# Token phase: first-layer products in fours on row tiles, one group ahead across tiles, two buffers of the ffn sum

## The diff under test

The operands of the first layer lie four times in the array, and four units make a group on four row tiles. A group is issued ahead of the second-layer products of the group before it, across the border of two steps too. There are eight `h_sb` instead of four, and two `z2` instead of one. The first half of the sum is transposed at unit 18 of its own step instead of unit 2 of the next, the second at unit 2 instead of 5, and `turn_q` comes at unit 25 instead of 28. Some of ScalarE's work moves by one unit. The preparation ahead of the loop is in another order. The normalisations were on VectorE before, and remain there.

```diff
+    WAYS = 4
-    SPAN = TILE + ROWS
+    SPAN = (WAYS - 1) * TILE + ROWS
-        z2, u_sb = sb("z2", [128, TILES, D]), sb("u_sb", [128, TILES, D])
+        z2, u_sb = two(sb, "z2", [128, TILES, D]), sb("u_sb", [128, TILES, D])
-        h_sb = [sb(f"h_sb{i}", [128, 512]) for i in range(4)]
+        h_sb = [sb(f"h_sb{i}", [128, 512]) for i in range(2 * WAYS)]
...
-            def hidden(p, g, u, warm):
-                if u == 0:
+            def hidden(p, g, j, warm):
+                if j == 0:
                     pe.wait_ge(qt_done, g + 1)
-                if warm or u >= 4:
-                    pe.wait_ge(*rectified(g, u - 4))
-                at = slice(TILE * (u % 2), TILE * (u % 2) + ROWS)
-                pe.matmul(ps_h[u % 4][:, :], w1t[at, ...], q_t[p][at, ...], start=True, stop=True).then_inc(h_ready, 1)
+                for k in range(WAYS):
+                    u = WAYS * j + k
+                    if warm or j:
+                        pe.wait_ge(*rectified(g, u - WAYS))
+                    at = slice(TILE * k, TILE * k + ROWS)
+                    pe.matmul(ps_h[k][:, :], w1t[at, ...], q_t[p][at, ...], start=True, stop=True).then_inc(h_ready, 1)
...
             def step(p, g, ahead=True, behind=True, warm=True):      # TensorE
-                for u in range(2):
-                    hidden(p, g, u, warm)
-                for u in range(UNITS):
-                    if u % 2 == 0 and u + 2 < UNITS:
-                        hidden(p, g, u + 2, warm)
-                        hidden(p, g, u + 3, warm)
-                    second(g, u, warm)
-                    if behind and u in (2, 5):
-                        turn_o(g - 1, u // 5, True)
-                    if ahead and u == 28:
-                        turn_q(g + 1, True)
+                for j in range(UNITS // WAYS):
+                    if j + 1 < UNITS // WAYS:
+                        hidden(p, g, j + 1, warm)
+                    elif ahead:
+                        hidden(1 - p, g + 1, 0, True)
+                    for u in range(WAYS * j, WAYS * j + WAYS):
+                        second(g, u, warm)
+                        if behind and u == 2:
+                            turn_o(g - 1, 1, True)
+                        if u == 18:
+                            turn_o(g, 0, warm)
+                        if ahead and u == 25:
+                            turn_q(g + 1, True)
...
             def rectify(g, u, warm):                                 # ScalarE
                 act.wait_ge(h_ready, UNITS * g + u + 1)
-                if warm or u >= 4:
-                    act.wait_ge(h_used, UNITS * g + u - 3)
-                nc.scalar.activation(h_sb[u % 4][:, :], ps_h[u % 4][:, :], ACT.Relu).then_inc(h_act, 1)
+                if warm or u >= 2 * WAYS:
+                    act.wait_ge(h_used, UNITS * g + u - 2 * WAYS + 1)
+                nc.scalar.activation(h_sb[u % (2 * WAYS)][:, :], ps_h[u % WAYS][:, :], ACT.Relu).then_inc(h_act, 1)
...
-                    if u == 2 and behind:
+                    if u == 3 and behind:
                         o_out(g - 1, 1, True) ...
-                    if u == 18:
+                    if u == 19:
                         o_out(g, 0, warm)
-                    if behind and u == 27:
+                    if behind and u == 28:
                         root(3, g - 1)
-                    if ahead and u == 30:
+                    if ahead and u == 31:
                         q_out(1 - p, g + 1)
...
-                pair = q_pack[:, :, 0:2 * TILE].rearrange("p r (n k) -> p r n k", n=2)
-                new = q_sm[:, 3].unsqueeze(2).to_broadcast([128, TILES, 2, Q])
+                tiles = q_pack[:, :, :].rearrange("p r (n k) -> p r n k", n=WAYS)
+                new = q_sm[:, 3].unsqueeze(2).to_broadcast([128, TILES, WAYS, Q])
...
             def add_ffn(p, g, h, warm):
                 dve.wait_ge(o_turned, 2 * g + h + 1)
                 if warm and h == 0:
                     dve.wait_ge(sum_stored, 16 * g)
-                    dve.wait_ge(u_done, g)
...
             first, n_first = chain(pre_chain, 0, NPRE)               # VectorE, ahead of the loop
+            link0(dve.memset(eps[:, :], EPS))
             pre_a(0, 0, 0, first)
+            dve.wait_ge(loaded, 16 * NLOAD)
...
             pre_b(0, 0, first)
+            link0(dve.memset(q_pack[:, :, :], 1.0))
...
```

More of the change, by code:

```diff
@@ L578, in token_phase @@
         NLOAD = 5 + 4 + 2
+        NPRE, NPOST = 23, 4
         x_v = x_d.rearrange("(g p r) d -> g p r d", p=128, r=TILES)
@@ L605, in residual, with store @@
                 sp.dma_start(res[:, :, :], grp(x_v, g)).then_inc(res_loaded, 16)
-            def store(g):
+            def store(p, g):
                 sp.wait_ge(sum_done, g + 1)
-                sp.dma_start(grp(s_v, g), z2[:, :, :]).then_inc(sum_stored, 16)
+                sp.dma_start(grp(s_v, g), z2[p][:, :, :]).then_inc(sum_stored, 16)
                 sp.wait_ge(u_done, g + 1)
@@ L628, in _ @@
                     load(i + 1 + p, 1 - p, 2 * i + p + 3, True)
-                    store(2 * i + p)
+                    store(p, 2 * i + p)
                     residual(2 * i + p + 1, True)
@@ L632, in _ @@
             for g in range(STEPS - 4, STEPS):
-                store(g)
+                store(g % 2, g)
                 if g + 1 < STEPS:
@@ L643, in residual, with scale2 @@
                 pool.tensor_tensor(res[:, :, :], res[:, :, :], rows[3], ALU.add).then_inc(res_done, 1)
-            def scale2(g):
+            def scale2(p, g):
                 pool.wait_ge(z2_norm, g + 1)
-                pool.tensor_tensor(z2[:, :, :], z2[:, :, :], rows[2], ALU.mult).then_inc(z2_scaled, 1)
+                pool.tensor_tensor(z2[p][:, :, :], z2[p][:, :, :], rows[2], ALU.mult).then_inc(z2_scaled, 1)
                 pool.wait_ge(z2_scaled, g + 1)
                 pool.wait_ge(res_done, g + 1)
-                pool.tensor_tensor(z2[:, :, :], z2[:, :, :], res[:, :, :], ALU.add).then_inc(sum_done, 1)
+                pool.tensor_tensor(z2[p][:, :, :], z2[p][:, :, :], res[:, :, :], ALU.add).then_inc(sum_done, 1)
             pool.wait_ge(loaded, 16 * NLOAD)
             residual(0)
-            with pool.Fori(0, STEPS - 1) as g:
-                scale2(g)
+            for g in range(2):
+                scale2(g, g)
                 residual(g + 1)
-            scale2(STEPS - 1)
+            with pool.Fori(1, STEPS // 2 - 1) as i:
+                for p in range(2):
+                    scale2(p, 2 * i + p)
+                    residual(2 * i + p + 1)
+            scale2(0, STEPS - 2)
+            residual(STEPS - 1)
+            scale2(1, STEPS - 1)
         @block.tensor
@@ L682, in turn_q @@
                 mm.then_inc(q_turned, 1)
-            def hidden(p, g, u, warm):
-                if u == 0:
+            def hidden(p, g, j, warm):
+                if j == 0:
                     pe.wait_ge(qt_done, g + 1)
-                if warm or u >= 4:
-                    pe.wait_ge(*rectified(g, u - 4))
-                at = slice(TILE * (u % 2), TILE * (u % 2) + ROWS)
-                pe.matmul(ps_h[u % 4][:, :], w1t[at, u % CHUNKS, :], q_t[p][at, (u // CHUNKS) * 512:(u // CHUNKS + 1) * 512], start=True, stop=True).then_inc(h_ready, 1)
+                for k in range(WAYS):
[3 more added lines that the diff above has]
+                    at = slice(TILE * k, TILE * k + ROWS)
+                    pe.matmul(ps_h[k][:, :], w1t[at, u % CHUNKS, :], q_t[p][at, (u // CHUNKS) * 512:(u // CHUNKS + 1) * 512], start=True, stop=True).then_inc(h_ready, 1)
             def second(g, u, warm):
@@ L696, in second @@
                     pe.wait_ge(o_done, 2 * g + h - 1)
-                pe.matmul(ps_o[h][:, :], w2t[:, c, :], h_sb[u % 4][:, :], start=(c == 0), stop=(c == CHUNKS - 1)).then_inc(h_used, 1)
+                pe.matmul(ps_o[h][:, :], w2t[:, c, :], h_sb[u % (2 * WAYS)][:, :], start=(c == 0), stop=(c == CHUNKS - 1)).then_inc(h_used, 1)
             def turn_o(g, h, warm):
@@ L707, in step @@
             def step(p, g, ahead=True, behind=True, warm=True):
-                for u in range(2):
-                    hidden(p, g, u, warm)
-                for u in range(UNITS):
-                    if u % 2 == 0 and u + 2 < UNITS:
-                        hidden(p, g, u + 2, warm)
-                        hidden(p, g, u + 3, warm)
-                    second(g, u, warm)
-                    if behind and u in (2, 5):
-                        turn_o(g - 1, u // 5, True)
-                    if ahead and u == 28:
-                        turn_q(g + 1, True)
+                for j in range(UNITS // WAYS):
[11 more added lines that the diff above has]
+                            turn_q(g + 1, True)
             turn_q(0, False)
+            hidden(0, 0, 0, False)
             step(0, 0, behind=False, warm=False)
@@ L727, in _ @@
             step(1, STEPS - 1, ahead=False)
-            for h in range(2):
-                turn_o(STEPS - 1, h, True)
```

(70 more changed lines are left out.)

## The program it belongs to

```python
def _quantum_attn(x, theta):
    a = x.reshape(B, S, 16, 8) + theta
    cp = jnp.cumprod(jnp.cos(a), axis=-1)
    return jnp.concatenate([cp[..., -1:], cp[..., 1:]], axis=-1).reshape(B, S, E)
def _quantum_ffn(x, phi):
    return jnp.cos(phi) * jnp.cos(x[..., :8])
x1 = _layernorm(x + _quantum_attn(x, theta_attn), gamma1, beta1)
q = _quantum_ffn(x1, phi_ffn)                     # 8 numbers a token
h = relu(einsum('bsq,fq->bsf', q, w1) + b1)       # 2048 numbers a token
ffn = einsum('bsf,ef->bse', h, w2) + b2           # 128
layer = _layernorm(x1 + ffn, gamma2, beta2)
# around it: t = t + layer(_ln_t(t)); the spectral layer then reads t and _ln_t(t)
```

## The kernel as it stood

| what | us |
|---|---|
| median of 3 runs (lowest, highest) | 2751.78 (2749.27, 2754.53) |
| the profiled execution's own time | 2743.54 |
| its span | 2741.8 |
| busy over the span: TensorE, VectorE, ScalarE | 2408.7, 1770.1, 1655.9 |
| first first-layer product (L690) to last second-layer start (L697) | 806.3 to 1421.3 |
| second layer (L697) busy, 1024 instructions | 513.1 |
| 770 to 800 us, ahead of the token loop: TensorE, VectorE busy | 2.72, 21.97 |

### One profiled run, no edit

The page is one execution under the profiler, slowest core; times in us unless marked ns, Lnnn a source line. Parts: engine busy times, 40 slices in busy tenths (PEclk is TensorE's granted clock), DMA queues, the critical chain, the costliest instruction groups (busy, mean ns, idle before and its releaser), DMA issues. The chain is left out here.

```text
span 2741.8 us, 93584 instructions
## 1 busy us (share of the span) xinstructions
PE 2408.7 (88%) x37584; PEld 1488.3 (54%) x37584; DVE 1770.1 (65%) x5444; ACT 1655.9 (60%) x3262; POOL 456.0 (17%) x458
## 2 busy tenths in 40 slices
PE   4889899898739999999976879999999999999955
PEld 3666666666513333333322227777777777777731
DVE  3666666666556888888842237777777776777722
ACT  3777777777536666666641226666666666666610
POOL 4122221111001121212221001111111111111100
PEclk8999999999959999999995789999999999999976
DMA  5322232222210111111118872334343333333369
GB/s 110 98 79 80 76 89 71 64 70 72 64 46 33 39 61 55 62 58 43 46 54 180 232 181 79 103 97 107 97 107 97 104 99 98 102 98 107 90 200 338
DMA packets 349358, 266.40 MB, mean 97 GB/s; under 512 B 102898, under 2 KB 312435, under 8 KB 347315
## 3 DMA queue, kind: packets, MB, share of 16 engines
q1 hardware_dynamic: 337362, 235.46, 30.8%
q0 software_dynamic: 2880, 16.78, 2.6%
q10 hardware_dynamic: 8704, 8.39, 0.9%
HBM read 147.50 MB, written 113.11 MB: 95 GB/s over the span
## 5 line engine op out<-in xcount | busy, mean ns | idle before, releaser
L1523 DVE COPY wf<-ps_w 128x512 f32<-128x512 f32 x1024 | 659.0, 686 | 272.0 <-PE ps_w L1417 266.8
L1488 ACT COPY wf<-ps_w 128x512 f32<-128x512 f32 x1024 | 572.3, 592 | 333.5 <-PE ps_w L1414 333.4
L1434 PE MATMUL ps_y<-wf,u_w 128*32 128x128 f32 x16384 | 554.1, 276 | 0.2 <-issue 0.2
L697 PE MATMUL ps_f<-h_sb,w2t 128*128 128x512 f32 x1024 | 513.1, 621 | 20.1 <-ACT h_sb L763 20.1
L1434 PEld LDWEIGHTS ps_y<-wf,u_w 128*32 128x32 f32 x16384 | 417.8, 110 | 54.2 <-issue 1.2
L763 ACT ACTIVATE h_sb<-ps_h 128x512 f32<-128x512 f32 x512 | 278.7, 594 | 157.4 <-PE ps_h L690 157.4
L1414 PE MATMUL ps_w<-v_w,mst 54*128 54x128 bf16 x4096 | 331.2, 219 | 6.9 <-ACT wf L1488 1.3
L1417 PE MATMUL ps_w<-v_w,mst 51*128 51x128 bf16 x4096 | 331.2, 219 | 0.0
L407 ACT ACTIVATE a_prob<-a_neg,a_nmax 128x308 f32<-128x308 f32 x512 | 285.5, 558 | 63.6 <-DVE a_nmax L460 63.5
L1414 PEld LDWEIGHTS ps_w<-v_w,mst 54*128 54x128 bf16 x4096 | 230.5, 95 | 142.2 <-ACT wf L1488 96.0
L401 ACT COPY a_prob_t<-a_ps_t 128x384 f32<-128x384 f32 x512 | 241.4, 472 | 94.6 <-PE a_ps_t L325 94.6
(11 more groups left out here) (206 smaller groups left out, 3010.9 us busy)
## 6 DMA issues: line engine op xcount, KB each, us to landing
prod_d<-y_sb SPq DMA_DIRECT2D x128, 256.0 KB, 2.2
sig_d<-spec SPq DMA_DIRECT2D x16, 1024.0 KB, 11.1
a_sig<-sig_d SPq DMA_DIRECT2D x64, 256.0 KB, 3.4
y_t<-prod_d SPq DMA_DIRECT2D x256, 64.0 KB, 2.8
inv_d<-g_sb SPq DMA_DIRECT2D x128, 128.0 KB, 2.8
g_in<-inv_d SPq DMA_DIRECT2D x16, 1024.0 KB, 7.4
a_v_win<-v_d SPq DMA_DIRECT2D x256, 55.0 KB
a_x_tok<-in_x POOLq DMA_DIRECT2D x32, 256.0 KB, 4.0
```

The lines of the kernel that those rows point to most:

```text
L697: pe.matmul(ps_o[h][:, :], w2t[:, c, :], h_sb[u % 4][:, :], start=(c == 0), stop=(c == CHUNKS - 1)).then_inc(h_used, 1)
L1434: mm = pe.matmul(ps_y[q][32 * j:32 * j + 32, (s % 4) * 128:(s % 4 + 1) * 128], by, wf[u % 2][:, col:col + 2, :], start=(c == 0), stop=(c = ...
L1488: nc.scalar.copy(wf[u % 2][:, 0:128, EG * g:EG * g + EG], bank(n, 0)[:, :].rearrange("p (e c) -> p c e", e=EG)).then_inc(p_copied, 1)
L1523: dve.tensor_copy(wf[u % 2][:, 128:256, EG * g:EG * g + EG], bank(n, 1)[:, :].rearrange("p (e c) -> p c e", e=EG)).then_inc(q_copied, 1)
```

## On the chip

The edit saved 0.61% of the run time.

The changed kernel took 2735.05 us (median of 5 runs, 2733.27 to 2740.38), the kernel before beside it 2752.12 us (median of 5, 2749.27 to 2758.46). The ratio is 0.9939, 95% interval 0.9922 to 0.9956: about 17 us faster, where 55 us were forecast.

The account below looks back on a forecast made before the run. The prediction took TensorE to bound the token loop; a step falling from 38.5 to 35.3 us saves 51 us over 16 steps, and reordered preparation about 4, giving likeliest 2697 us, range 2668 to 2727.

Parts of the forecast that it names:

- 55 us were forecast: Whole kernel: 51 us from 16 steps of the token loop and about 4 us from the reordered preparation.
- TensorE bounds the loop, busy nearly throughout: Token loop before the change: TensorE sets the 38.5 us step, at full clock; VectorE has work for 33.5 of 40 us.
- 2.7 us a step: Rest of a 38.5 us step beyond 35.8 us of undisturbed rounds: transposes and a stall at the step's start.
- VectorE's own cycle is near 34.7 us: Token loop after the change: VectorE's work of 32.2 us a step plus about 2.5 us of smaller waits.
- 35.3 us a step: Expected step after the change, above TensorE alone at about 33.5 us; saves 3.2 us a step, 51 us in 16.
- Four products on four row tiles take TensorE as long as two: First layer: eight pair starts of 0.32 us and part of eight gaps go, saving 2.6 to 4 us a step.
- The stall at the step's border goes: Earlier group start and transposes remove about 1.2 us of TensorE stall, and VectorE's ps_t wait, 15.5 us in four steps.
- an overrun by table loads: ScalarE: rectifications take 2.4 of about 4 us a group; a table load (1.28 us) with its activation overruns the rest.
- The forecast's other way: Token loop: three engines wait 0.5 us in each of eight groups; step 38.8 us, 2757 us; chance of slower 0.03.
- The reordered preparation gives about 4 us: Ahead of the token loop: reordered preparation, with first statistics before the weights arrive, saves about 4 us.

## Review

### Why the prediction was wrong

**The main cause.** A step of the token loop, 32 units of a first-layer product, its rectification and its second-layer product, is set by a ring through VectorE and ScalarE, not by TensorE alone. On the way out VectorE works about 25 us from the first square root of a step to `q_sm`, the small tile from which `q_t` is made. ScalarE, one sequence with fixed places, takes `q_sm`'s cosine behind unit 25; the way back runs from there to the first root of the next step, behind unit 4. Mainly those 11 units go at TensorE's pace. Measured over some 12 steps: 25.1 us out and 13.4 back before, 26.1 and 12.2 after, so 38.5 and 38.4 us a step; most of the 5.8 us that the loop gained came in its first and last steps. (Before the change VectorE didn't meet the root, which was ready 1.5 us early, but waited just ahead of it for the transposes into `ps_t` behind unit 2.) Moving that root one unit forward in the changed kernel, with no work taken away, brought the ratio from 0.9939 to 0.9858, 22 us.

**"TensorE bounds the loop, busy nearly throughout": wrong before the change by little.** A busy share close to full doesn't show what sets the pace. Of the 2.7 us a step that were put down to transposes and the stall at the step's start, 0.9 us were late starts behind `q_sm`. With two passes of VectorE (2.45 us a step) left out of the kernel before, the step fell from 38.5 to 37.6 us and the kernel to 0.9932 of its time; TensorE's own sequence needed those 37.6, as VectorE then waited 5.5 us a step for `ps_t` and ScalarE no longer for `q_sm`. The ring stood 0.9 us above it, and what TensorE saves can show only in the part of the ring that goes at its pace.

**"VectorE's own cycle is near 34.7 us", and from it 35.3 us a step: this is the step that failed.** The forecast gave VectorE a cycle of its own, where the cycle runs through ScalarE's fixed places and TensorE's units. It was counted as VectorE's work, 32.2 us, and 2.5 us of small waits, with the wait for `ps_t` taken as one that the change removes. That wait did go, 15.5 us in four steps to none. But the ring only closed at another place: VectorE then waited 11.9 us in four steps for ScalarE's square roots, most of it for the first, which stands at unit 4 however early VectorE is ready. The ring is 38.4 us long where 34.7 were counted: undisturbed it would be 36.6 (25.1 out and 11.5 back), and the slower clock and the slower passes below add the rest. The sign was in the trace of the kernel before: ScalarE waited 7.0 us in four steps for `q_sm` while VectorE waited 15.5 us for `ps_t`. When one engine waits for a second in every step, and the second for work that the first holds up, that points to a ring, and its length is read from one engine's timeline, not from busy sums.

**"Four products on four row tiles take TensorE as long as two": right.** A group of four with its second layer takes 3.96 us, two rounds of two took 4.48; eight groups give 4.2 us a step, just above the forecast 2.6 to 4. No run had the fours alone; this is read from the traces.

**"The stall at the step's border goes": right, but others came.** TensorE's groups now start late where ScalarE waits for VectorE. Counted from a group's first product to its second layer, less the usual 0.33 us, late starts came to 46.5 us in 480 us of the changed kernel and 21.5 us before. The forecast saw that ScalarE can't work ahead in four banks, and put it at an overrun by table loads. The overrun is a wait: ScalarE holds the rectifications of half a group behind a cosine whose input isn't there. The Trainium skill, in "PSUM — Partial Sum Buffer", section "Engine vs sequencer instructions", says that ScalarE's queue is strictly first in, first out; the trace agrees, 21.0 us of waits for `q_sm` in 13 steps with rectifications ready behind them.

**The forecast's other way, waits of 0.5 us in each of the eight groups of a step, which stays at 38.8 us: near in size, wrong in place.** The 46.5 us are 3.7 a step, but starts late by over 0.3 us stood in two groups of eight, at the cosine of the next step's tokens (behind unit 9) and at `q_sm`'s. Its 2757 us also left out what the preparation gives.

**Not foreseen: the clock.** Behind ten of the 14 starts that were late by over 2 us the granted clock is 0.50 for about 3 us or, once, about 7; the mean of the loop fell from 1.00 to 0.96. In 6 of 12 steps this lies on the way back, which then takes 12.9 us instead of 11.5: 0.7 us a step on average, a good part of the 1.9 us by which undisturbed units shorten it. In 4 other steps it lies on the way out, and there VectorE waits 1.7 to 3.3 us for the second normalisation's root, behind unit 21, instead of 0.4: another 0.6 us a step. One such wait, behind a fall of the clock from 1079.6 to 1083.0 us:

```profile
1090.98 0.20 DVE L844 RECIPROCAL rstd<-sd 128x8 f32<-128x8 f32 x1 [1.71 <-ACT sd L754]
```

**"The reordered preparation gives about 4 us": too small.** The way from the attention phase to the first product fell by 7.0 us, and the new order alone brought the kernel before to 0.9964 of its time (0.9947 to 0.9981), some 9 us.

**Where one ring isn't enough.** With the same two passes left out of the changed kernel, a ring of one way out and one way back asks for 39 us less; some 7 were measured. ScalarE's wait for the input of the next step's first cosine, at unit 9 in the middle of a group, had been hidden beside the ring and now set the step. With that cosine put at the group's end, behind unit 11, as well, the kernel took 0.9799 of the time before, 36.0 us a step at a mean clock of 1.00 (0.9767 to 0.9831). With the cosine moved alone and all work kept, the time didn't change (0.9942): ScalarE's wait for the cosine's input fell from 10.8 to 1.3 us in 480 us, and that for `q_sm` rose from 21.0 to 38.0. Both fit one picture: ScalarE meets VectorE at fixed units, and each stretch between meetings takes the longer of VectorE's time and the units' time.

**The longer way out.** In the changed kernel the way out is longer by 1.1 us than before. Some 0.6 us are the waits for the second root where the clock fell. Another 0.4 are VectorE's passes: those of the first normalisation take 3.05 us a step instead of 2.15 and those of the second 3.03 instead of 3.56, as GpSimd's passes now fall beside others of them (below). With the first root one unit earlier it grows by a further 1.1 us; that is again VectorE's first passes beside GpSimd, 6.05 us for the first normalisation and the two operations behind it instead of 4.97. What stays open is why the clock fell behind some late starts and not behind others.

### What to carry to other kernels

When engines wait for each other in every step, follow one item around, from one meeting to the next, and add up the stretches; the saving here counted only in the stretch that goes at the saved engine's pace. An engine that serves two others in a fixed order needs its waits at places where the one behind it isn't stopped, at the end of a group rather than in the middle, and when units become faster the places have to move with them. A pause of TensorE costs more than its length if the clock falls behind it.

### What the runs showed of the hardware

A pause of TensorE of 1.44 us (1019.56 to 1021.00 us in the changed kernel) was followed by a granted clock of 0.50 until about 1025 us; one of 1.51 us, ending at 1059.58, by none. The Trainium skill, in "TensorE: Matmul & The Clock Gate", section "Part 1: The HAM clock gate", gives two levels, 1.2 and 2.4 GHz; the windows agree, with 0.50 and 1.00 and values between them only where a window holds both.

VectorE's normalisation of `x_in` takes 2.15 us for eight passes when GpSimd is idle, as at 1083.30 us of the kernel before. In the changed kernel with the first root one unit earlier GpSimd starts a pass at 1099.06 us, and the same eight passes take 3.94 (first VectorE, then GpSimd):

```profile
1099.35 3.94 DVE L846 TENSOR_SCALAR y<-x_in,mv,rstd 128x128 f32<-128x128 f32 x8
```

```profile
1099.06 2.35 POOL L646 TENSOR_TENSOR t_res<-t_res,rows 128x1024 f32<-128x1024 f32 x1 [16.48 <-DMA t_res<-attended_d]
```

The Trainium skill, in "GPSIMD Engine Reference", section "1. Specifications", says that GpSimd shares its SBUF interfaces with VectorE; these rows agree. Over 850 to 1330 us one of these passes took a mean of 450 ns in the changed kernel against 342 before, so a transfer that lands at another time can lengthen VectorE's part of a ring.
